# A macaron block with a selective scan: no masks of carry and history, and every hl subtraction on POOL

**Profiler page.** One profiled execution on the slowest core, in us unless ns is written; L12 is line 12 of the kernel. 1 busy time (PEld: TensorE's weight loads), 2 busy tenths in 40 slices (PEclk: granted clock), 3 DMA queues, 4 the chain that ended last, 5 costly groups with the idle time before them and its releaser, 6 DMA issues.

```text
span 2882.6 us, 52248 instructions
## 1 busy us (share of the span) xinstructions
PE 2634.3 (91%) x17415; PEld 2025.6 (70%) x17415; DVE 2541.5 (88%) x3289; ACT 1881.7 (65%) x4368; POOL 2416.8 (84%) x2176
## 2 busy tenths in 40 slices
PE   5777899999999999999999999999999999998868
PEld 4555677776877777686777768687776768776645
DVE  6468899999999999999999999999999999998872
ACT  7274757676675767667576666767676666867541
POOL 1168889898898989889899989999898899989881
PEclk9888899999999999999999999999999999999988
DMA  7012223222322322222222222222222222223220
GB/s 266 30 54 64 57 62 79 50 60 72 66 69 58 79 51 63 74 61 71 59 74 56 68 65 63 72 58 74 58 76 58 56 72 63 69 58 76 51 71 13
DMA packets 95314, 194.44 MB, mean 67 GB/s; under 512 B 12684, under 2 KB 32712, under 8 KB 94536
## 3 DMA queue, kind: packets, MB, share of 16 engines
q0 software_dynamic: 20736, 75.51, 13.5%
q1 hardware_dynamic: 74312, 115.60, 12.6%
HBM read 106.66 MB, written 8.91 MB: 40 GB/s over the span
## 4 chain that ended last, share of the span: by engine, by line
PE 41%; POOL 22%; DVE 16%; issue 12%; ACT 3%; DMA 1%; POOLq 0%; DVEq 0%; ACTq 0%
POOL h L802 12%; PE ps L1686 12%; PE ps L1697 10%; PE ps L1709 8%; DVE h L1394 8%; PE ps L1643 5%; POOL h L817 4%; PE ps L1758 4%; DVE y L1423 2%; POOL hl L903 2%; DVE xc L1467 1%; ACT ps L1058 1%; DVE act L1439 1%; DVE act L1431 1%; DMA xw<-h 1%
## 5 line engine op out<-in xcount | busy, mean ns | idle before, releaser
L802 POOL TENSOR_TENSOR h<-u,bb 128x1024 f32<-128x1024 f32 x512 | 1258.5, 2458 | 13.8 <-POOL u L912 3.6
L1394 DVE TENSOR_TENSOR_SCAN h<-ps,h 128x512 f32<-128x512 f32 x1024 | 1190.7, 1206 | 47.3 <-POOL h L806 38.8
L1058 ACT ACTIVATE ps<-delta,a_neg 128x255 f32<-128x255 f32 x2048 | 875.8, 469 | 444.5 <-DVE h L1394 440.1
L1686 PE MATMUL ps<-xh,q_up 128*128 128x256 f16 x2048 | 465.8, 274 | 32.3 <-DVE xl L1308 21.3
L1686 PE MATMUL ps<-xh,q_gate 128*128 128x256 f16 x2048 | 465.4, 274 | 22.2 <-DVE xw L1500 15.1
L1643 PE MATMUL ps<-ident,h 128*128 128x128 f32 x2944 | 403.7, 279 | 87.3 <-DVE y L1423 83.5
L1423 DVE SCALAR_TENSOR_TENSOR y<-ps,ccur,y 128x512 f32<-128x512 f32 x672 | 468.1, 738 | 6.1 <-PE ps L1643 5.2
L1686 PE MATMUL ps<-xl,q_up 128*128 128x256 f16 x2048 | 465.9, 274 | 0.0
L1686 PE MATMUL ps<-xl,q_gate 128*128 128x256 f16 x2048 | 465.0, 274 | 0.0
L1643 PEld LDWEIGHTS ps<-ident,h 128*128 128x128 f32 x2944 | 342.9, 143 | 161.3 <-issue 70.1
L903 POOL TENSOR_TENSOR hl<-act,hh 128x512 f16<-128x512 f32 x240 | 294.9, 1229 | 122.7 <-ACT hh L1083 119.8
(11 more groups left out here) (135 smaller groups left out, 3805.5 us busy)
## 6 DMA issues: line engine op xcount, KB each, us to landing
xw<-h POOLq DMA_DIRECT2D x144, 512.0 KB, 4.5
bb<-b_scratch SPq DMA_DIRECT2D x224, 256.0 KB, 3.1
cplane<-c_scratch SPq DMA_DIRECT2D x144, 128.0 KB, 3.0
xs<-in_L_attn_resid_dram SPq DMA_DIRECT2D x17, 512.0 KB, 3.7
out_dram<-xs SPq DMA_DIRECT2D x15, 512.0 KB, 4.2
wraw<-in_L_ffn_W_up_dram SPq DMA_DIRECT2D x4, 1024.0 KB, 9.3
wraw<-in_L_ffn_W_gate_dram SPq DMA_DIRECT2D x4, 1024.0 KB, 12.2
wraw<-in_L_ffn_W_down_dram SPq DMA_DIRECT2D x4, 1024.0 KB, 14.2
```

The lines of the kernel that those rows point to most:

```text
L802: pl.tensor_tensor(h[:, (STEPS * i + s) % RING, :, :], u[:, :, :], bb[:, q % 2, s % PLANES:s % PLANES + 1, :].broadcast_to([P, HE, CH]), A ...
L1058: ins = ac.activation(abar[r][:, e, 1:], delta[:, k, 1:], ACT.Exp, scale=a_neg[:, k, n:n + 1])
L1394: v.tensor_tensor_scan(hr, abar[r].rearrange("p e t -> p (e t)"), hr, 0.0, ALU.mult, ALU.add).then_inc(scanned, 1)
L1686: ins = te.matmul(pp[:, f * CH:(f + 1) * CH], w[:, d, col:col + P], part[:, d, :], start=(d == 0 and part is xh), stop=(d == DB - 1 and pa ...
```

**Old kernel.**

| | before |
|---|---|
| time, median of 3 | 2889.46 us |
| the profiled execution | 2884.44 us |
| its span | 2882.6 us |
| PE busy | 2634.3 us, 91% |
| DVE busy | 2541.5 us, 88% |
| POOL busy | 2416.8 us, 84% |
| ACT busy | 1881.7 us, 65% |
| chain that ended last | PE 41%, POOL 22%, DVE 16%, issue 12%, ACT 3%, DMA 1% |

**Computes.**

```python
conv = conv_general_dilated(x_in, conv_w, window_strides=(1,), padding=[(D_CONV - 1, 0)], ...)   # zeros before a sequence
x = _silu(conv + conv_b)
delta = softplus(x @ W_delta_1 @ W_delta_2 + b_delta_2)
A = -exp(A_log)
def step(h, inp):
    d_l, B_l, C_l, x_l = inp
    h = h * exp(d_l[:, :, None] * A) + (d_l * x_l)[:, :, None] * B_l[:, None, :]
    return h, einsum('ben,bn->be', h, C_l)
h0 = zeros((batch, E, N))                       # the state starts at zero in every sequence
# feed-forward: hidden = silu(up) * gate; out = hidden @ ternary(W_down).T
```

**Modification.** In chunks that begin a sequence, nothing is carried: the first decays, their product with carry, the addition to column 0 of `h`, the edge terms of the convolution and their addition are left out, and no mask is run in any chunk. The third part: the `hl` of pair 6 of the first layer goes from DVE to POOL. Switches that were empty before (u times B on DVE, gating on DVE, a tap on POOL) are taken out, and two waits of the DMA queue's engine become one. The slot lists and the orders within a slot stay.

```diff
-LOW_ON_DVE = {1: [6], 2: []}
-MASK_1 = 7
-MASK_0 = 26
-MASK_H = 0
+EDGES_AT = 0
...
+def begins(c):
+
+    return c % CPB == 0
...
+def carried_before(c):
+
+    return sum(not begins(k) for k in range(c))
...
-                    need(pool, x0_ready, 2 * i + half + 1)
-                if s in UB_ON_DVE:
-                    return
+                    if not begins(i):
+                        need(pool, x0_ready, 2 * carried_before(i) + half + 1)
...
+                hs = h[:, (STEPS * i + s) % RING, :, :]
+                ins = pl.tensor_tensor(hs, u[:, :, :], bb[:, q % 2, s % PLANES:s % PLANES + 1, :].broadcast_to([P, HE, CH]), ALU.mult)
+                if begins(i):
+                    ins.then_inc(ub_ready, 1)
+                    return
+                ins.then_inc(ub_step, 1)
+                need(pool, ub_step, STEPS * carried_before(i) + s + 1)
+                pl.tensor_tensor(hs[:, :, 0], hs[:, :, 0], a0[:, half, :, n], ALU.add).then_inc(ub_ready, 1)
...
             def first_state(c, half):
-                need(pool, a0_ready, 2 * c + half + 1)
-                need(pool, masked, 2 * c - 1 + half)
+                if begins(c):
+                    return
+                need(pool, a0_ready, 2 * carried_before(c) + half + 1)
+                need(pool, carry_saved, STEPS * (c - 1) + N * (half + 1))
...
             def edges(c):
-                need(pool, hist_masked, c + 1)
-                need(pool, edge_added, 2 * c)
+                if begins(c):
+                    return
+                need(pool, conv_begun, QT * c)
+                need(pool, edge_added, 2 * carried_before(c))
...
             def add_edges(ph, i, half):
                 c = i + 1
-                need(pool, edge_step, EDGE_STEPS * (c + 1))
+                if begins(c):
+                    return
+                need(pool, edge_step, EDGE_STEPS * (carried_before(c) + 1))
...
                     for kind, p in hidden_units(ph, s):
-                        if p not in LOW_ON_DVE[kind]:
-                            hidden_low(ph, i, kind, p)
+                        hidden_low(ph, i, kind, p)
...
             def first_decay(c, half):
+                if begins(c):
+                    return
...
-            def conv_tanh(i, half):
+            def conv_tanh(ph, i, half):
                 c = i + 1
-                need(sc, edge_added, 2 * c + turn(half) + 1)
+                if begins(c):
+                    for q in (2 * half, 2 * half + 1):
+                        bk, before = job_no(ph, i, f"IN_{q}")
+                        need(sc, bank_used[bk], before + 1)
+                    need(sc, conv_step, conv_steps(ph, i, 2 * turn(half) + 2))
+                else:
+                    need(sc, edge_added, 2 * carried_before(c) + turn(half) + 1)
...
-            v.memset(keep[:, :], -1).then_inc(dve_const, 1)
...
-            def mask_carry(c, half, saved):
...
-                    for kind, p in hidden_units(ph, s - 1):
-                        if p in LOW_ON_DVE[kind]:
-                            hidden_low(ph, i, kind, p)
-                    if s == MASK_H and "IN_0" in PHASES[ph]:
-                        mask_history(i + 1)
-                    if s == MASK_1 and ph in ("loop", "last"):
-                        mask_carry(i, 1, STEPS * i)
-                    if s == MASK_0 and ph in ("first", "loop"):
-                        mask_carry(i + 1, 0, STEPS * i + N)
```

More of the change, by code:

```diff
@@ L252 @@
     assert set(ORDER[_ph]) == _has and len(SLOTS[_ph]) == STEPS
-FAR_ON_POOL = []
 NBANK = 4
@@ L258 @@
 ACTS = 2
-UB_ON_DVE = []
-Z_ON_DVE = []
-LOW_ON_DVE = {1: [6], 2: []}
 UB_LATE = [3, 8, 15, 16, 17, 22, 23, 24, 26]
@@ L360, in elems_before @@
     return sum(whole) + sum(k < s for k in elem_of(c))
-def ub_before(c, s, on_dve):
-    mine = [k for k in range(STEPS) if (k in UB_ON_DVE) == on_dve]
-    return len(mine) * c + sum(k < s for k in mine)
+def begins(c):
+    return c % CPB == 0
+def carried_before(c):
+    return sum(not begins(k) for k in range(c))
 def rows_before(c, s):
@@ L387 @@
 JOBS = {(ph, p): [n for n in ORDER[ph] if BANK_OF[ph][n] == p] for ph in PHASES for p in range(NBANK)}
-def far_on_pool(ph, half):
-    return ph != "fill" and half in FAR_ON_POOL
 def conv_steps(ph, i, turns):
[L397 to L406, removed]
+    return ((TAPS - 1) * 2 - 1) * (QT * (i + 1) + turns)
 def job_no(ph, i, name):
@@ L502, in macaron_kernel @@
         ones = sb("ones", [P, P])
-        keep = sb("keep", [P, NCH], i32)
         eps_c = sb("eps_c", [P, TB])
@@ L556, in macaron_kernel @@
         y = sb("y", [P, TB, HE * P])
-        far_tap = [xn[:, :, :].rearrange("p t d -> p (t d)").rearrange("p (e t) -> p e t", e=HE), tmp_h]
         ps = ctx.enter_context(nc.psum_tensor("ps", [P, 8, 512], f32))
@@ L571, in macaron_kernel @@
         abar_zero = sem("abar_zero")
-        const_zero, const_ready, dve_const = sem("const_zero"), sem("const_ready"), sem("dve_const")
+        const_zero, const_ready = sem("const_zero"), sem("const_ready")
         abs_ready, asum_ready, asums_ready = sem("abs_ready"), sem("asum_ready"), sem("asums_ready")
@@ L580, in macaron_kernel @@
         ub_step, ub_ready, abar_ready = sem("ub_step"), sem("ub_ready"), sem("abar_ready")
-        dve_ub_step, dve_ub_ready = sem("dve_ub_step"), sem("dve_ub_ready")
-        a0_ready, masked, x0_ready = sem("a0_ready"), sem("masked"), sem("x0_ready")
+        a0_ready, x0_ready = sem("a0_ready"), sem("x0_ready")
         b_stored, c_stored = sem("b_stored"), sem("c_stored")
@@ L594, in macaron_kernel @@
         hh_ready, hl_ready = sem("hh_ready"), sem("hl_ready")
-        hist_masked, edge_step = sem("hist_masked"), sem("edge_step")
+        edge_step = sem("edge_step")
         conv_begun, conv_step, edge_added = sem("conv_begun"), sem("conv_step"), sem("edge_added")
-        far_added = sem("far_added")
         ctanh_ready, xc_ready, xw_ready = sem("ctanh_ready"), sem("xc_ready"), sem("xw_ready")
@@ L705, in load_planes @@
                     last = max(s for s in range(STEPS) if planes_of(s) == (q - 2) % LOADS)
-                    need(sp, ub_ready, ub_before(c - (q < 2), last + 1, False))
-                    sp.sem_inc(sp_go, 1)
-                    need(sp, dve_ub_ready, ub_before(c - (q < 2), last + 1, True))
+                    need(sp, ub_ready, STEPS * (c - (q < 2)) + last + 1)
                     sp.sem_inc(sp_go, 1)
@@ L778, in scan_columns @@
                 pl.tensor_scalar(a_neg[:, :, :], a_neg[:, :, :], -1.0, None, ALU.mult).then_inc(a_done, 1)
-                pool.wait_ge(dve_const, B + 3)
                 pool.wait_ge(vec_step, 2)
@@ L878, in edges @@
                 pl.tensor_tensor(edge2[:, :, :], hist[:, :, 2:], w[2].broadcast_to([P, EB, 1]), ALU.mult).then_inc(edge_step, 1)
-                need(pool, edge_step, EDGE_STEPS * c + 3)
+                need(pool, edge_step, EDGE_STEPS * carried_before(c) + 3)
                 pl.tensor_tensor(edge[:, :, 0:2], edge[:, :, 0:2], edge1[:, :, :], ALU.add).then_inc(edge_step, 1)
-                need(pool, edge_step, EDGE_STEPS * c + 4)
+                need(pool, edge_step, EDGE_STEPS * carried_before(c) + 4)
                 pl.tensor_tensor(edge[:, :, 0:1], edge[:, :, 0:1], edge2[:, :, :], ALU.add).then_inc(edge_step, 1)
@@ L893, in add_edges @@
                 pl.tensor_tensor(xx, xx, edge[:, half * HE:(half + 1) * HE, :], ALU.add).then_inc(edge_added, 1)
-                if far_on_pool(ph, half):
-                    xx = xc[:, half * HE:(half + 1) * HE, TAPS - 1:]
-                    pl.tensor_tensor(xx, xx, far_tap[half][:, :, TAPS - 1:], ALU.add).then_inc(far_added, 1)
             def hidden_low(ph, i, kind, p):
@@ L906, in u_of @@
             def u_of(c, half):
-                need(pool, ub_ready, ub_before(c, half * N, False))
-                need(pool, dve_ub_ready, ub_before(c, half * N, True))
+                need(pool, ub_ready, STEPS * c + half * N)
                 need(pool, delta_ready, 2 * c + half + 1)
@@ L937, in run @@
                         state_times_c(*done)
-                    if s == MASK_H and "IN_0" in has:
+                    if s == EDGES_AT and "IN_0" in has:
                         edges(i + 1)
@@ L945, in run @@
                     for q in range(QT):
-                        if after(ph, f"YT_{q}", 0, s) and q not in Z_ON_DVE:
+                        if after(ph, f"YT_{q}", 0, s):
                             gated(ph, i, q)
                     for kind, p in hidden_units(ph, s):
-                        if p not in LOW_ON_DVE[kind]:
-                            hidden_low(ph, i, kind, p)
+                        hidden_low(ph, i, kind, p)
                     if after(ph, "DN1_1", 0, s):
@@ L1101, in conv_in @@
                     ac.activation(xc[:, b, :], pp[:, e * CH:(e + 1) * CH], ACT.Identity, scale=w, bias=cb[:, b:b + 1])
[L1102 to L1111, removed]
+                need(sc, edge_step, EDGE_STEPS * carried_before(i + 2))
```

(34 more changed lines are left out.)

**Forecast.** PE mostly sets the pace mid-run; chunk 0 waits for DVE and POOL. Gains of 8 to 9, 10 and 4 us make 22 off 2889.5, less 4 for subtractions behind POOL's multiply: about 2871 us, range 2848 to 2889.

**Effect.** The changed kernel takes 2837.73 us (median of 4 runs, 2836.66 to 2838.65), the kernel before 2888.86 us (2886.77 to 2891.93) beside it. The profiled execution of after has a span of 2834.9 us.

What follows compares the result with a forecast made beforehand.

Steps and rivals of the forecast that it cites:

- the DVE operations that were moved or dropped lie mostly where PE sets the pace: In the twelve chunks that begin no sequence, moved or dropped DVE operations save 0.3 us each, 4 us together.
- The chain of waits on which the step rested: In mid-run, PE and its issue carry the larger part; POOL's multiply of u and B carries 14.7%.
- Beginning chunks: 8 to 9 us in chunk 0 and 10 us in the other three: Chunk 0 waits for DVE and POOL, gaining 8 to 9 us; chunks 4, 8, 12 gain 3.5 us each, 10 together.
- 4 us back for subtractions that stand behind a multiply on POOL: On POOL, moved hl subtractions now stand behind a multiply of 2.46 us, costing 4 us of the gain.
- The rival that went with it: Subtraction queued on POOL delays up and gate products 3 us in 12 ordinary chunks: near 2905 us; slower by over 0.2%: 0.10.
- Each chunk takes 172 us.: In the middle of the run each chunk of 256 tokens takes 172 us, with PE busy 164.8.
- The 7 us that PE was said to have to give: In mid-run chunks of 172 us PE is busy 164.8, so it has some 7 us to give.

**Why the prediction had the right side and too small a size.**

**The main cause of the 51.1 us.** In the kernel before, the hl subtraction of pair 6 ran on DVE in slot 10 of every iteration. In 11 of the 14 iterations of the loop it started 0.05 to 0.09 us after POOL's multiply of u and B, in two more 0.3 to 0.4 us after it, and it was held until the multiply had ended: 2.81 us in place of 0.67 us, in a stretch where the scans, the additions to y and the units of the feed-forward all queue behind it on DVE. Over the run it took 38.5 us instead of about 11. The change cures that twice: the subtraction leaves DVE, and without the masks DVE would have come ahead of POOL anyway. With the move alone the kernel took 2854.7 us (34.1 us less); with the masks left out alone, the subtraction still on DVE, 2859.7 us (29.1 us less) and the subtraction took 11.1 us in all; the two gains are for the most part the same one. Two more kernels kept all masks. In one the subtraction was on POOL and an operation of the same length with one SBUF input stood in its place: 2860.8 us, so work of that length costs 6 us there and not 34. In the other the subtraction was merely placed 1.3 us later on DVE: it lasted 1.54 us, and the kernel took 2872.4 us, 15.4 us less with the same instructions.

**The gain in parts.** Masks left out: 29.1 us, while the subtractions get shorter by 27.4 us in all. The carried terms left out on top: 12.5 us, net of three collisions that come back (in three iterations of beginning chunks POOL, without its small additions, is first again). The subtraction moved on top of both: 9.5 us, of which some 5 us are these three. Together 51.1 us. In another order the parts are others: the move alone 34.1 us, then masks and carried terms together 17.0 us.

**The step that failed: the DVE operations that were moved or dropped lie mostly where PE sets the pace, so an ordinary chunk gains 0.3 us and all twelve 4 us.** Ordinary iterations gained 2.3 to 2.9 us each, and moving the one subtraction was worth 34.1 us by itself. At slot 10 it was DVE that set the pace. In the 13 iterations of the loop in which the subtraction was held, PE waited 1.62 to 1.67 us for the additions to y right behind it; in the changed kernel these 13 waits are gone. The waits of PE on these additions, total, count and longest, before and then after:

```profile
PE ps L1643 <- DVE y L1423: 83.5, 46, 9.1
```

```profile
PE ps L1546 <- DVE y L1357: 59.9, 33, 8.5
```

The chain of waits on which the step rested could not show it. It was read over 1400 to 1580 us, and the only subtraction of pair 6 in that stretch is the one at 1533.87 us, the single one of the loop that was not held. The clue was in another row: the same subtraction took 2406 ns on DVE and 1229 ns on POOL, and a mask of 64 elements a partition took 1216 ns. The mean of 2406 was used as a price of work and not asked about; its minimum of 667 and median of 2810 say that it is a wait.

**Beginning chunks: 8 to 9 us in chunk 0 and 10 us in the other three.** The sum was nearly right by luck: two errors cancel. With the subtraction on POOL in both kernels, leaving out masks and carried terms is worth 17.0 us, against 18 to 19 us forecast. By the stores of B in these two traces, the iteration of chunk 0 gained 3.5 us, the iterations around the other three beginning chunks 4.5, 5.0 and 3.8 us, and the remaining eight together nothing (-0.4 us). So chunk 0 got less than half of what it was given, and the others a third more. The window of 220 to 400 us that stood for chunk 0 holds the last 105 us of its scans and then those of chunk 1. POOL was relieved of 42.8 us in small additions and their gaps; at most 17.0 us, 40%, reached the end.

**4 us back for subtractions that stand behind a multiply on POOL.** With the move alone, the place of the subtraction gains 35.9 us over the 14 iterations and the iterations as a whole 32.6 us, so 3.3 us are lost elsewhere, most of them around slot 21 (0.1 us in most iterations, 1.1 us in one). That is the size that was forecast, but whether this is its cause was not tested. The rival that went with it (up and gate products late by 3 us in each ordinary chunk, an end near 2905 us) did not occur.

**"Each chunk takes 172 us."** The windows were cut 172 us wide, but an iteration takes 166.3 us. The 7 us that PE was said to have to give are the idle time of that window, not of an iteration. Neither entered the sum.

**Masks.** With the subtraction off DVE they are worth nothing in ordinary iterations: the 1.1 us won at slot 26 are given back in the next slot in the trace after, as in the trace without masks alone. What they did was to set when DVE arrived at slot 10. Which of the three masks shifts it was not tried. The duration of a carry mask, min/median/max in the kernel before, shows the pattern of the subtraction, which makes a wait inside it likely; no run tested that:

```profile
L1400 DVE TENSOR_TENSOR carry<-carry,keep x30: 284/1246/1399, 284.4 to 2676.2; 128x64 int32<-128x64 int32 x30
```

**What to carry to other kernels.**

Look at the minimum and the median of an operation, not at its mean alone: the subtraction whose median was four times its minimum (2.81 and 0.67 us, same shape each time) waited inside itself, and the row gave 0.0 us of idle time before it. And read a chain of waits over several iterations before a step rests on it: here the only one in the stretch was the exception. Where DVE and POOL each ran an operation with two SBUF operands, the one that started second was longer by up to the rest of the other's, so a short operation on DVE should not follow closely on the start of a long one on POOL. A form with one SBUF input was not held here (0.67 us), nor one with an operand in PSUM (0.68 us), and another order in the slot took 1.3 us off it (1.54 us in place of 2.82). And when two changes each cure the same collision, their gains don't add: test each alone and each taken back.

**What was not expected of the hardware.**

A difference of 0.17 us in the start of one operation decided 2.1 us per iteration: 0.08 us behind the multiply it lasted 2.82 us, 0.09 us ahead of it 0.67 us, with the multiply stretched from 2.35 to 2.80 us. The order was stable from one iteration to the next within each trace, and the runs of each kernel lie within 0.7 to 5.2 us of each other, less than the 15 to 34 us that a cure of the tie was worth, so a kernel can sit on the bad side of such a tie for its whole length. The two-input subtraction beside POOL took anything from 0.67 to 2.84 us, while bn_stats with one SBUF input took 0.66 to 0.67 us in the same place, there mostly beside a subtraction on POOL. The other subtraction of this size on DVE, that of the low half of x, has one operand in PSUM; its line in the kernel before shows nearly the same duration all 64 times, 16 of which start within one of POOL's operations of 2.3 us and more:

```profile
L1308 DVE TENSOR_TENSOR xl<-ps,xh x64: 680/684/692, 40.6 to 2834.4; 128x512 f16<-128x512 f32 x64
```
